# Scan layer: output projection moved into banks of the state sums, a second slot for xc, side work of the next chunk placed anew over the 16 steps

**Profiler page.** How to read it: one execution, slowest core, us unless ns; L and a number is a source line. 1 busy time by engine, 2 the same in 40 slices (tenths; PEclk the granted TensorE clock), 3 DMA queues, 4 the chain that set the end, 5 groups by cost and what they waited for, 6 DMA issues and landing times. The chain is left out here.

```text
span 10241.2 us, 158256 instructions
## 1 busy us (share of the span) xinstructions
PE 7837.9 (77%) x38534; PEld 3972.6 (39%) x38534; DVE 7679.8 (75%) x10627; ACT 5995.3 (59%) x9862; POOL 6242.1 (61%) x5957
## 2 busy tenths in 40 slices
PE   7999999997656777777777777777777777777665
PEld 5777777775432222222222222222222222222243
DVE  5555555555976888888888888888888888888798
ACT  3444444444656666666666666666666666666465
POOL 0111111113866777777777777777777777777788
PEclk9999999998768888888888888888888888888777
DMA  2112012201223343434343434343434343434322
GB/s 45 25 38 38 13 37 38 38 13 54 92 80 111 116 128 116 128 116 128 116 128 116 128 116 128 116 128 116 128 116 128 116 128 117 128 117 127 96 93 89
DMA packets 759906, 979.87 MB, mean 96 GB/s; under 512 B 295737, under 2 KB 394810, under 8 KB 759450
## 3 DMA queue, kind: packets, MB, share of 16 engines
q1 hardware_dynamic: 759450, 975.39, 33.2%
HBM read 664.61 MB, written 109.05 MB: 76 GB/s over the span
## 5 line engine op out<-in xcount | busy, mean ns | idle before, releaser
L1281 DVE TENSOR_TENSOR_SCAN mamba_state<-mamba_ps,mamba_carry,mamba_inflow 128x512 f32<-128x512 f32 x3072 | 3733.1, 1265 | 180.2 <-ACT mamba_ps L1418 179.2
L1560 POOL TENSOR_TENSOR mamba_state<-mamba_state,mamba_c_all 128x1536 f32<-128x1536 f32 x1024 | 3524.3, 3442 | 188.3 <-POOL mamba_carry L1555 188.3
L1418 ACT ACTIVATE mamba_ps<-mamba_spread,mamba_a_neg 128x512 f32 (+1 forms) x3072 | 1972.3, 682 | 896.8 <-DVE mamba_state L1281 886.7
L1265 DVE TENSOR_TENSOR mamba_inflow<-mamba_spread,mamba_ps 128x1024 f32<-128x1024 f32 x1024 | 1249.5, 1220 | 621.9 <-ACT mamba_ps L1407 538.6
L1649 PE MATMUL mamba_ps<-mamba_state,mamba_fold 128*64 128x512 f32 x6144 | 1676.1, 688 | 38.7 <-POOL mamba_state L1560 38.7
L482 POOL COPY conv_staged<-conv_wide 64x240 f32 x640 | 285.6, 446 | 2109.1 <-PE conv_ps L506 1711.0
L1539 POOL TENSOR_TENSOR mamba_inflow<-mamba_spread,mamba_b_all 128x512 f32<-128x512 f32 x1024 | 1303.5, 1273 | 2.3 <-DMA mamba_spread<-mamba_raw 2.3
L408 ACT ACTIVATE conv_slope<-conv_ps,conv_coef 128x500 f32<-128x500 f32 x960 | 730.7, 768 | 573.3 <-PE conv_ps L515 526.9
L283 DVE TENSOR_TENSOR conv_poly<-conv_ps,conv_slope 128x500 f32<-128x500 f32 x960 | 647.4, 678 | 536.4 <-ACT conv_slope L408 534.3
L1605 PE MATMUL mamba_ps<-mamba_u_t,mamba_w_taps 96*64 96x512 f32 x2304 | 887.3, 737 | 115.2 <-ACT mamba_raw L1363 112.8
L1555 POOL TENSOR_TENSOR mamba_carry<-mamba_state,mamba_ones 128x3 f32<-128x3 f32 x1024 | 200.9, 196 | 1255.1 <-DVE mamba_state L1281 1253.9
(11 more groups left out here) (127 smaller groups left out, 10723.5 us busy)
## 6 DMA issues: line engine op xcount, KB each, us to landing
mamba_b_all<-bc_rows SPq DMA_DIRECT2D x2048, 128.0 KB, 2.8
mamba_c_all<-bc_rows SPq DMA_DIRECT2D x2048, 128.0 KB, 2.8
mamba_spread<-mamba_raw SPq DMA_DIRECT2D x768, 256.0 KB, 4.1
mlp_tok<-x SPq DMA_DIRECT2D x256, 192.0 KB, 2.4
conv_raw<-in_x SPq DMA_DIRECT2D x16, 1536.0 KB, 16.0
conv_image<-in_x SPq DMA_DIRECT2D x32, 768.0 KB, 9.1
x<-conv_image SPq DMA_DIRECT2D x32, 768.0 KB, 7.7
x<-mlp_tok SPq DMA_DIRECT2D x128, 192.0 KB, 1.9
```

Of the source, the lines that this page charges most:

```text
L1265: v.tensor_tensor(inflow[:, i % 2, 0:DVE_J, :], spread_of(n, i % 2, 1)[:, 0:DVE_J, :], ps[:, B_BANK, :].unsqueeze(1).to_broadcast([128, DV ...
L1281: v.tensor_tensor_scan(state[:, i % STATES, j, :], ps[:, DECAY_BANK + j, :], inflow[:, i % 2, j, :], start, ALU.mult, ALU.add).then_inc(st ...
L1418: ins = s_.activation(ps[:, DECAY_BANK + j, :], spread_of(n, i % 2, 0)[:, j, :], ACT.Exp, scale=a_neg[:, j, i // 2:i // 2 + 1])
L1560: g_.tensor_tensor(state[:, i % STATES, :, :], state[:, i % STATES, :, :], c_all[:, i % C_SLOTS, :].unsqueeze(1).to_broadcast([128, JB, T] ...
```

**Old kernel.**

- time, median of 3 runs: 10242.53 us (10241.12 to 10246.55)
- profiled execution, its own time: 10243.36 us
- its span: 10241.2 us
- TensorE / VectorE / ScalarE / GpSimd busy, share of the span: 77% / 75% / 59% / 61%
- mean granted TensorE clock, share of full speed: 0.855
- 3072 scans on VectorE (L1281), busy, mean of one: 3733.1 us, 1265 ns
- 1024 products with c on GpSimd (L1560), busy, mean of one: 3524.3 us, 3442 ns

**Task.**

```python
def _mamba(u, W_in, conv_w, conv_b, W_x, W_dt, b_dt, A_log, D, W_out):
    xz = jnp.einsum('blc,ec->ble', u, W_in)
    xs, z = jnp.split(xz, 2, axis=-1)
    xp = jnp.pad(xs, ((0, 0), (d_conv - 1, 0), (0, 0)))
    xc = sum((xp[:, k:k + L, :] * conv_w[:, k] for k in range(d_conv))) + conv_b
    xc = jax.nn.silu(xc)
    dbc = jnp.einsum('bld,ed->ble', xc, W_x)
    dt = dbc[..., :dt_rank]
    Bm = dbc[..., dt_rank:dt_rank + d_state]
    Cm = dbc[..., dt_rank + d_state:]
    delta = jax.nn.softplus(jnp.einsum('blr,dr->bld', dt, W_dt) + b_dt)
    A = -jnp.exp(A_log)
    dA = jnp.exp(delta[..., None] * A)
    dBu = delta[..., None] * Bm[:, :, None, :] * xc[..., None]
    def step(h, inp):
        dA_t, dBu_t, C_t = inp
        h = dA_t * h + dBu_t
        y = jnp.einsum('bdn,bn->bd', h, C_t)
        return (h, y)
    ...
    y = jnp.swapaxes(ys, 0, 1) + xc * D
    y = y * jax.nn.silu(z)
    return jnp.einsum('bld,cd->blc', y, W_out)

# layer 1
x = x + _mamba(layernorm(x), ...)
t = t + _ffn(layernorm(t), ...)
```

**Modification.** The output projection writes into banks 0 and 1, which the gated product has just left, rather than into bank 7; both its halves run in step 4, where they were at steps 8 and 12. The gated product takes the last slot of the state tile, and xc gets a second slot. The SiLU of xc and that of the gate are two functions with a copy of b between them; the skip product stands behind the product for dbc. Normalizing is in two halves, and the statistics, v, e, logs, back, normalizing, transposing and the first input projection stand one to two steps earlier. Spreading delta out (by DMA) stands one step later.

```diff
...
-        xc = sb("xc", [128, JB, T])
+        xc = sb("xc", [128, 2, JB, T])
...
+        gated = state[:, STATES - 1, :, :]
...
-        gated = sb("gated", [128, JB, T])
...
+        def slot_of(tile, m):
+
+            return slot(tile, m, 2).rearrange("p s j t -> p (s j) t")
+
...
-                    if i in (9, 10, 11) and not last:
-                        spread_out(n + 1, i - 9)
-                    if i == 13 and not first:
+                    if i in (10, 11, 12) and not last:
+                        spread_out(n + 1, i - 10)
+                    if i == 7 and not first:
                         store(n - 1)
...
-                v.tensor_tensor(gated[:], ps[:, 0:JB, :], slot(gate, n, 2).rearrange("p s j t -> p (s j) t"),
-                                ALU.mult).then_inc(gated_ready, 1)
+                v.tensor_tensor(gated, ps[:, 0:JB, :], slot_of(gate, n), ALU.mult).then_inc(gated_ready, 1)
 
             def to_result(n, half):
                 dve.wait_ge(projected, n * 2 + half + 1)
                 out = slot(tok, n, SLOTS)[:, :, :, 2 * half:2 * half + 2, :].rearrange("p s b i c -> p (s b) i c")
-                v.tensor_tensor(out, out, ps[:, BANK_7, 0:4 * C].rearrange("p (i b c) -> p b i c", i=2, b=2),
+                v.tensor_tensor(out, out, ps[:, half, 0:4 * C].rearrange("p (i b c) -> p b i c", i=2, b=2),
                                 ALU.add).then_inc(result_ready, 1)
 
...
+                    if i == 6 and not (isinstance(n, int) and n + 2 >= COUNT):
+                        statistics(n + 2)
                     scan(n, i, not last)
-                    if i == 8 and not (isinstance(n, int) and n + 2 >= COUNT):
-                        statistics(n + 2)
-                    if i == 8 and not first:
+                    if i == 4 and not first:
                         to_result(n - 1, 0)
-                    if i == 13 and not first:
                         to_result(n - 1, 1)
 
...
-            def silus(m):
+            def silu_of_xc(m):
                 act.wait_ge(raw_read, (m + 1) * 2 * JB)
-                wait_past(act, skipped, m)
-                s_.activation(xc[:], raw[:, 0, :, :], ACT.Silu).then_inc(xc_ready, 1)
-                s_.activation(slot(gate, m, 2).rearrange("p s j t -> p (s j) t"), raw[:, 1, :, :], ACT.Silu
-                              ).then_inc(gate_ready, 1)
+                wait_past(act, skipped, m - 1)
+                settle(act)
+                s_.activation(slot_of(xc, m), raw[:, 0, :, :], ACT.Silu).then_inc(xc_ready, 1)
+
+            def silu_of_gate(m):
+                s_.activation(slot_of(gate, m), raw[:, 1, :, :], ACT.Silu).then_inc(gate_ready, 1)
                 nc.scalar.preload_act_table_set("natural_log_exp_and_others")
 
...
             def body(n, first, last):
                 more = not (isinstance(n, int) and n + 2 >= COUNT)
                 for i in range(N):
                     if not last:
-                        if i == 0:
-                            to_raw(n + 1, 0)
                         if i == 2:
                             to_raw(n + 1, 3)
-                        if i == 4:
-                            to_raw(n + 1, 5)
+                        if i == 3:
+                            to_raw(n + 1, 4)
                         if i == 6:
-                            to_dbc(n + 1)
+                            to_v(n + 1, 0)
                         if i == 7:
-                            to_v(n + 1, 1)
+                            to_e(n + 1, BLOCK_0, 1)
                         if i == 8:
-                            to_e(n + 1, BLOCKS_1_2, 2)
+                            to_log(n + 1, BLOCK_0, 1)
                         if i == 9:
-                            to_back(n + 1, BLOCK_0, 1)
-                    if i == 15 and more:
-                        to_u(n + 2, 1)
+                            to_log(n + 1, BLOCKS_1_2, 2)
                     if i < N - 2:
                         copy_b(n, i + 2)
                     elif not last:
                         copy_b(n + 1, i + 2 - N)
+                    if i == 5 and not last:
+                        silu_of_gate(n + 1)
                     if i in (10, 11, 12) and not last:
                         to_delta(n + 1, i - 10)
                     if i < N - 1:
...
                         if i == 1:
                             to_raw(n + 1, 2)
                         if i == 3:
-                            to_raw(n + 1, 4)
+                            to_raw(n + 1, 5)
                         if i == 4:
-                            silus(n + 1)
+                            silu_of_xc(n + 1)
+                        if i == 5:
+                            to_dbc(n + 1)
                         if i == 6:
-                            to_v(n + 1, 0)
+                            to_v(n + 1, 1)
                         if i == 7:
                             to_v(n + 1, 2)
-                            to_e(n + 1, BLOCK_0, 1)
                         if i == 8:
-                            to_log(n + 1, BLOCK_0, 1)
+                            to_e(n + 1, BLOCKS_1_2, 2)
                         if i == 9:
-                            to_log(n + 1, BLOCKS_1_2, 2)
-                        if i == 10:
+                            to_back(n + 1, BLOCK_0, 1)
                             to_back(n + 1, BLOCKS_1_2, 2)
-                    if i == 10 and more:
-                        guess_root(n + 2)
-                    if i == 12 and more:
-                        normalize(n + 2)
-                    if i == 14 and more:
-                        to_u(n + 2, 0)
+                    if more:
+                        if i == 9:
+                            guess_root(n + 2)
+                        if i == 11:
+                            normalize(n + 2, 0)
+                        if i == 12:
+                            normalize(n + 2, 1)
+                        if i == 13:
+                            to_u(n + 2, 0)
+                        if i == 14:
+                            to_u(n + 2, 1)
+                        if i == 15:
+                            to_raw(n + 2, 0)
 
...
+                    if i == 7 and more:
+                        variances(n + 2)
                     if i == 9 and more:
-                        variances(n + 2)
-                    if i == 10 and more:
                         refine(n + 2)
 
...
             def transpose(m, b):
+                pe.wait_ge(normed_ready, m * 2 + b + 1)
                 if b == 0:
-                    pe.wait_ge(normed_ready, m + 1)
-                    if not (isinstance(m, int) and m <= 2):
-                        pe.wait_ge(result_ready, m * 2 - 2)
                     wait_past(pe, delta_ready, m * JB)
                     wait_past(pe, dx_ready, m * JB)
                 else:
...
                 pe.wait_ge(xc_ready, m + 1)
                 pe.wait_ge(raw_read, (m + 1) * 2 * JB)
                 for j in range(JB):
-                    ins = t.matmul(ps[0:4 * N + 2 * R, BANK_7, :], w_x[:, j, :], xc[:, j, :],
+                    ins = t.matmul(ps[0:4 * N + 2 * R, BANK_7, :], w_x[:, j, :], slot_of(xc, m)[:, j, :],
                                    start=j == 0, stop=j == JB - 1)
...
             def skip(n):
                 wait_past(pe, gated_ready, n)
+                pe.wait_ge(result_ready, n * 2 + SEED)
+                settle(pe)
                 for j in range(JB):
-                    ins = t.matmul(ps[:, j, :], d_diag[:, j, :], xc[:, j, :], start=True, stop=False)
+                    ins = t.matmul(ps[:, j, :], d_diag[:, j, :], slot_of(xc, n)[:, j, :], start=True, stop=False)
                 ins.then_inc(skipped, 1)
 
             def accumulate(n, pair):
...
                 pe.wait_ge(gated_ready, n + 1)
                 for i in range(2):
                     for j in range(JB):
-                        ins = t.matmul(ps[:, BANK_7, i * 2 * C:(i + 1) * 2 * C],
+                        ins = t.matmul(ps[:, half, i * 2 * C:(i + 1) * 2 * C],
                                        gated[:, j, :].rearrange("d (p i) -> d i p", i=PER)[:, 2 * half + i, :],
                                        w_out[:, j, :], start=j == 0, stop=j == JB - 1)
                 ins.then_inc(projected, 1)
...
             def body(n, first, last):
                 more = not (isinstance(n, int) and n + 2 >= COUNT)
                 for i in range(N):
-                    if not last:
-                        if i == 0:
-                            project_in(n + 1, 1)
-                            project_in(n + 1, 2)
-                        if i == 1:
-                            project_in(n + 1, 3)
+                    if not last and i == 0:
+                        project_in(n + 1, 1)
+                        project_in(n + 1, 2)
                     if i == 1 and not first:
                         accumulate(n - 1, N // 2 - 1)
                     if not last:
+                        if i == 1:
```

(78 more changed lines are left out.)

**Outcome.** The kernel now needs 2.6% less time.

The kernel takes 9976.33 us (median, 9966.17 to 9979.88), where the kernel before took 10244.54 us in the same session: a ratio of 0.9737, 95% interval [0.9723, 0.9752], or 268 us less. The sign was forecast; 268 us are 40% of the 670 that were. Per chunk it is 268 / 64 = 4.2 us.

A forecast was written before the change was run, and what follows sets the result against it. VectorE's 83 us of work a chunk was the floor, with 17.1 us of waits beside it. Weighing waits removed against new ones, it took about 10.5 us a chunk times 64, 670 us: 9570 us, range 9380 to 9800.

The forecast's parts named there:

- The sign: Whole kernel: it gets faster, chance 0.93, against 0.02 for within 0.2% and 0.05 for slower.
- The sum: Scan layer: about 10.5 us a chunk gained, times 64 is 670 us, giving 9570 us.
- the 7 to 10 us of 17 that were to remain: VectorE in the scan layer: seven to ten of its 17 us of waits a chunk remain after the change.
- VectorE sets the pace, and its work stays: Scan layer: VectorE, busy 83.09 of a chunk's 102.40 us, sets the pace; no arithmetic goes, so 83 us is the floor.
- 1.7 us a chunk for the output projection's result: Step 4: the output projection leaves bank 7 and its result is added long after its products; 1.7 us a chunk go.
- 4.2 us ahead of the second dx: Before step 10: all four terms of delta come earlier, so the 4.2 us in front of the second dx go.
- the 3.46 us behind the SiLUs: Around the two SiLUs: VectorE's wait of 3.46 us shrinks to an estimated 1.5 us.
- The early start of the input projections: Next chunk's input projections: starting sooner, they free some 3 us a chunk.
- An accumulation ahead of the fourth input projection, 1.5 to 3 us: TensorE: an accumulation of 2.80 us now stands ahead of the fourth input projection, a new wait of 1.5 to 3 us.
- The first v behind the skip product and an accumulation, 1.5 to 3 us: TensorE: the first v queues behind the skip product and an accumulation, a new wait of 1.5 to 3 us.
- the way to end slower that the forecast feared: Steps 1 to 6: TensorE holds ScalarE before each copy of b, new waits exceed 17 us a chunk; 10300 us.
- The last term of the first delta later in step 9, 1.5 us: Step 9: the first delta's last term comes later, close to the dx that wants it, a new wait of 1.5 us.

**Why the forecast was right in its sign and wrong in its size.**

**What made the kernel faster.** The change gained 268 us (10244.54 to 9976.33), and all of it hangs on the earlier start of the next chunk's input projections: with the transposes, the copies into u and the first input projection put back to their old steps alone, the kernel took 10243.1 us beside 10243.4 for the kernel before. Started one to two steps sooner, the projections no longer hold up VectorE. Its waits for the copies of b in steps 1 and 3, with the decay behind the first (2.16 + 0.67 + 1.38 us in one chunk), are gone, though ScalarE still waits up to 2.21 us for one of them. The other parts took waits away and made about as many, some 13 us each way in one chunk. This doesn't show them to be worthless, as they were measured together with the two new waits below. Whether the early start alone would have brought the gain was not tried.

**The sum is the step that failed.** The forecast listed the waits that go, 1.7 + 4.2 + 2.0 + 3 = 10.9 us a chunk, and the waits that come, 1.5 to 3 twice and 1.5, together 4.5 to 7.5. It then put the gain at about 10.5 us a chunk, or 670 us. That is the first list with next to nothing taken off for the second; nor does it follow from the 7 to 10 us of 17 that were to remain, which would give 7 to 10 gained. By the forecast's own terms 3.4 to 6.4 us a chunk are gained, some 220 to 410 us, which would be 9835 to 10025 us. The measured 268 us lie within that, but by luck, as both lists were too short. In one chunk of either trace some 17 us of VectorE's waiting went and 13.4 came (5.25 + 0.78 + 5.20 + 1.62 + 0.54); over some 60 chunks its largest groups of waits fell from 17.1 us a chunk to 12.6.

**VectorE sets the pace, and its work stays.** Right: it was busy 83.09 us of a chunk before and 82.98 after, and the chunk became shorter by what it waits less.

**The waits that were to go.** Right, all of them: 1.7 us a chunk for the output projection's result, 4.2 us ahead of the second dx, and the 3.46 us behind the SiLUs, of which the forecast had left 1.5 and none stayed. The early start of the input projections was put at 3 us and took away 4.2. Smaller waits went too that the forecast didn't name, such as 1.09 and 0.78 us in step 8.

**An accumulation ahead of the fourth input projection, 1.5 to 3 us.** Wrong on the side of caution: ScalarE waits 2.21 us for this projection, but VectorE not at all, because the chain before it had started early enough. With the late start put back, VectorE waited 3.21 us here.

**The first v behind the skip product and an accumulation, 1.5 to 3 us.** This term was mis-sized: VectorE waits 5.25 us for the copy of b and 0.78 for the decay behind it. v's product comes 5.6 us behind the end of dbc, and dbc itself took 5.40 us at a granted clock of 0.50 rather than 2.79 at 1.00, as TensorE had idled 4.47 us ahead of it. ScalarE stood 6.11 us at v with the copy of b behind. In the kernel before, dbc had stood behind the skip product and an accumulation, and took 2.79 us behind 0.27 us of idling. With skip and accumulation put ahead of dbc again, the wait for the copy fell to 0.55 us and the time to 9734.17 us. So the way to end slower that the forecast feared, TensorE holding ScalarE ahead of each copy of b, came about for one copy a chunk.

**The last term of the first delta later in step 9, 1.5 us.** The other mis-sized term: 5.20 us. The forecast had no term for the clock; TensorE had idled 5.04 us for the last term, and the sum took 6.31 us rather than 3.67. The 4.2 us ahead of the second dx went, and came back ahead of the first. The trace of before held this price already: there TensorE idled 5.58 us for the last term of the second delta, and the dx behind it waited those 4.2 us. With that term put back to the head of step 9 alone, the time fell to 9830.81 us.

**A term that the sum left out.** Spreading delta out one step later had no price in it. In step 15 ScalarE waits 1.87 us for that DMA ahead of a decay, and VectorE 1.62 us behind it. That is read from the trace; no run has tried it.

**What the two mis-sized places are worth.** With both put back, the kernel took 9593.83 us (ratio 0.9364, [0.9348, 0.938]), 382 us less than the change; put back one at a time they brought 245 and 145. That this comes within 24 us of the forecast of 9570 doesn't confirm the forecast: its 10.5 us a chunk had next to nothing in them for the new waits, and this kernel has less than half of the two largest left (2.25 us of 5.25 ahead of the inflow, 1.37 and 0.76 ahead of the second and third dx where 5.20 and 0.54 stood ahead of the first and third).

**How much of it was the clock.** With the order of the change and twelve products of constants more in TensorE's two idle times, dbc ran at 1.00 in 2.79 us, the first sum of delta in 3.70, VectorE's two waits fell to 2.30 and 2.48 us, and the time to 9729.91 us. So about half of each wait was the order and half the lower clock. The Trainium skill says on its page "TensorE: Matmul & The Clock Gate" (What's actually happening): "the default state is throttled, and activity releases the throttle." The trace agrees: 0.50 for dbc behind the idling, 1.00 for the same dbc behind work.

ScalarE ran the copy of b, 0.60 us long, only behind a v that it had waited 6.11 us for. The Trainium skill says on its page "PSUM — Partial Sum Buffer" (Engine vs sequencer instructions) that the queues of ScalarE, VectorE and GpSimd are strict first in, first out; the trace agrees with these numbers.

**What to carry to other kernels.**

Take the waits that a change makes off the waits that it removes before you state a time, and check that what is gained and what is left add up to what was there.

When side work is placed anew in engines that run in order, price a new wait by the whole queue in front of it on the other engine, at the clock that this engine will have behind its idle time, and not by the one instruction that was moved. Ask then what stands behind the waiting instruction on its own engine: here a copy of 0.60 us that the pacing engine needed stood behind a wait of 6.11 us. A part that shows no gain may hold one, hidden by a wait that another part makes, so take the parts back one at a time and two together.

**What the runs showed of the hardware that was not expected.**

Work whose result nobody uses made the kernel faster: 12 products of constants a chunk, 4.04 and 4.14 us in the two idle times, kept TensorE's granted clock at 1.00 and brought 253 us, as much as the better order of step 5 did (245 us).
